# A softplus by a sigmoid in place of a polynomial, one ScalarE-made state in place of two, and projections and decays moved within a step

### Which function is being tuned?

```python
dt = jax.nn.softplus(dt_r @ dt_w + dt_b)
A = -jnp.exp(A_log)

def step(h, inp):
    u_t, dt_t, B_t, C_t = inp
    h = jnp.exp(dt_t[..., None] * A) * h + (dt_t * u_t)[..., None] * B_t[:, None, :]
    y_t = jnp.einsum('bds,bs->bd', h, C_t)
    return (h, y_t)
```

### What does the change do?

The correction of the softplus is 2 * sigmoid(-|x| - ln 2) in place of the polynomial, at full width, by the larger of the two; the logarithm now takes 1 - 2^-23 as its added constant. ScalarE computes the sigmoid, with a table load before and after it, then exponential and logarithm at full width in slot 8; VectorE has one operation of full width, in slot 11, whose inputs and output are in SBUF. GpSimd makes dt and dt*u at full width. OWNS is (8,): state 12 is now made as the others are. In slots 7 and later ScalarE's decays stand ahead of the projections' evictions; the projections stand a slot earlier, and the two of dt (slots 6 and 7) ahead of the sum of that slot. Cut to its core:

```diff
-OWNS = (8, 12)
+OWNS = (8,)
...
-        OWN_LOADS, OWN_INPUTS = ((2, 8), (4, 8))
+        OWN_LOADS, OWN_INPUTS = ((2,), (4,))
...
 # GpSimd
-                nc.gpsimd.tensor_tensor(dt[m.par][:, cols], relu[:, cols], logs[:, cols], ALU.add).then_inc(ph.dt, 1)
+                nc.gpsimd.tensor_tensor(dt[m.par][:], relu, logs[:], ALU.add).then_inc(ph.dt, 1)
...
-                dt_slots = (10, 11)
-                step_slots = (11, 12)
+                dt_slot, step_slot = 11, 12
...
 # ScalarE
-                ahead = {0: (1, 2), 1: (3,), 2: (4, 5), 3: (6,)}
-                ahead.update({s: (s + 2,) for s in range(5, NS - 2)})
+                ahead = {0: (1, 2), 1: (3, 4), 2: (5,)}
+                ahead.update({s: (s + 2,) for s in range(4, NS - 2) if s != 9})
...
+                    if s == 7:
+                        act.wait_ge(ph.pre_mm, U_MM * (m.n + 1))
+                        act.wait_ge(ph.us, 2 * m.n + 2)
+                        nc.scalar.activation(absx, both_banks, ACT.Abs, bias=bias)
+                        nc.scalar.activation(relu, both_banks, ACT.Relu, bias=bias).then_inc(ph.pre_ev, 1)
...
-                def log_parts(m, s):
-                    if s in (8, 9):
...
+                def log_parts(m, s, current):
+                    if s == 8:
+                        act.preload_act_table_set(SIGMOID)
+                        act.wait_ge(ph.pre_ev, U_EV * (m.n + 1))
+                        if not m.m1:
+                            act.wait_ge(ph.bcx, m.n + 1)
+                        nc.scalar.activation(sig, absx, ACT.Sigmoid, bias=minus_ln2, scale=-1.0).then_inc(ph.sig, 1)
+                        act.preload_act_table_set(LN_EXP)
+                        if current is not None and current.m1:
+                            decay(current, 11)
+                        wait(act, ph.dt, m.n)
+                        nc.scalar.activation(logs[:], absx, ACT.Exp, scale=-1.0).then_inc(ph.ex, 1)
+                        act.wait_ge(ph.ex, m.n + 1)
+                        nc.scalar.activation(logs[:], logs[:], ACT.Ln, bias=one_c).then_inc(ph.ln, 1)
...
+                        if q.m1 and s >= 7:
+                            for t in ahead.get(s, ()):
+                                decay(q, t)
...
 # TensorE
-                    if s in (2, 3):
+                    if s in (1, 2):
...
-                    if s in (5, 6):
+                    if s in (4, 5):
...
-                    if s in (7, 8):
+                    if s in (6, 7):
...
+                        early = left > 0 and s in (6, 7)
...
+                            if h == 0 and early:
+                                before(q + 1, s, left > 1 and (q + 2).m1)
                             if lag:
                                 sum_states(*lag, h)
...
 # VectorE
-                    if j == 0:
-                        nc.vector.scalar_tensor_tensor(out=qbank, in0=qbank, scalar=REST, in1=ex, op0=ALU.add, op1=ALU.mult).then_inc(ph.poly, 1)
-                    if j == 1:
-                        nc.vector.scalar_tensor_tensor(out=ln, in0=qbank, scalar=1.0 / 3.0, in1=ln, op0=ALU.mult, op1=ALU.min).then_inc(ph.poly, 1)
+                def log_part(m):
+                    dve.wait_ge(ph.ln, m.n + 1)
+                    dve.wait_ge(ph.sig, m.n + 1)
+                    nc.vector.scalar_tensor_tensor(out=logs[:], in0=sig, scalar=2.0, in1=logs[:], op0=ALU.mult, op1=ALU.max).then_inc(ph.log, 1)
...
-                mid_steps = {11: 1, 12: 3}
-                end_steps = {10: 0, 11: 2}
+                log_slot = 11
```

More of the change, by code:

```diff
@@ L1 @@
+import math
 from contextlib import ExitStack
@@ L28 @@
 LN_EXP = "natural_log_exp_and_others"
+SIGMOID = "sigmoid_and_others"
 SILU = "silu_and_others"
@@ L138, in fed @@
     return PLAIN * q.n + plain_upto(s)
-HALF_B = -0.75
-REST = 3.0 - HALF_B ** 2
-ABOVE_ONE = 1.0 + 2.0 ** -23
+BELOW_ONE = 1.0 - 2.0 ** -23
+LN_2 = math.log(2.0)
 def build(nc, a, out):
@@ L170, in build @@
         cst = sb("cst", [P, 4])
-        eps_c, one_c, half_b, eps2_c = cst[:, 0:1], cst[:, 1:2], cst[:, 2:3], cst[:, 3:4]
+        eps_c, one_c, minus_ln2, eps2_c = cst[:, 0:1], cst[:, 1:2], cst[:, 2:3], cst[:, 3:4]
         gate_of = sb("gate_of", [P, E])
@@ L215, in build @@
             raw = sb("raw", [P, 3, L], to=st)
-            absx, relu, expx = raw[:, 0, :], raw[:, 1, :], raw[:, 2, :]
+            absx, relu, sig = raw[:, 0, :], raw[:, 1, :], raw[:, 2, :]
             dt = [sb(f"dt{p}", [P, L], to=st) for p in range(2)]
@@ L280, in build @@
         banks = (pbank, qbank)
+        both_banks = psum[:, 6:8, :].rearrange("p a b -> p (a b)")
         fbank, lbank, tbank = psum[:, 0, :], psum[:, 1, 0:2 * E * 4], psum[0:E * CH8, 1, 2 * P:3 * P]
@@ L329, in __init__ @@
                 self.c_in = [of(f"c_in{p}") for p in range(4)]
-                self.us, self.ex, self.ln = of("us"), of("ex"), of("ln")
+                self.us, self.sig, self.ex, self.ln = of("us"), of("sig"), of("ex"), of("ln")
                 self.m_mm, self.m_ev, self.sq, self.rstd, self.xp = of("m_mm"), of("m_ev"), of("sq"), of("rstd"), of("xp")
                 self.gsq, self.grs = of("gsq"), of("grs")
-                self.poly_in = of("poly_in")
                 self.b_row, self.own_b, self.own_a = of("b_row"), of("own_b"), of("own_a")
-                self.dbu, self.scan, self.y1, self.poly, self.dt, self.dtu = (
-                    of("dbu"), of("scan"), of("y1"), of("poly"), of("dt"), of("dtu"))
+                self.dbu, self.scan, self.y1, self.log, self.dt, self.dtu = (
+                    of("dbu"), of("scan"), of("y1"), of("log"), of("dt"), of("dtu"))
                 self.pads = of("pads")
@@ L342, in build @@
         ph = Scans()
-        U = 8
-        OWN_LOADS, OWN_INPUTS = ((2, 8), (4, 8))
+        U_MM, U_EV = 8, 7
+        OWN_LOADS, OWN_INPUTS = ((2,), (4,))
         def g_par(s):
@@ L397, in load_pre @@
             def load_pre(m):
-                wait(sp, ph.pre_ev, U * ((m + -2).n + 1))
+                wait(sp, ph.pre_ev, U_EV * ((m + -2).n + 1))
                 carry_wait(sp, passed)
@@ L418, in block_rows @@
                     src = image_of(R, m)
-                wait(sp, ph.pre_mm, U * ((m + -2).n + 1))
+                carry_wait(sp, passed)
+                wait(sp, ph.pre_mm, U_MM * ((m + -2).n + 1))
                 carry_wait(sp, passed)
@@ L565, in _ @@
             nc.gpsimd.memset(cst[:, 0:1], EPS).then_inc(consts, 1)
-            nc.gpsimd.memset(cst[:, 1:2], ABOVE_ONE).then_inc(consts, 1)
-            nc.gpsimd.memset(cst[:, 2:3], HALF_B).then_inc(consts, 1)
+            nc.gpsimd.memset(cst[:, 1:2], BELOW_ONE).then_inc(consts, 1)
+            nc.gpsimd.memset(cst[:, 2:3], -LN_2).then_inc(consts, 1)
             nc.gpsimd.memset(cst[:, 3:4], EPS2).then_inc(consts, 1)
@@ L653, in split, with step, scaled_step @@
                     nc.gpsimd.tensor_tensor(lo, b_rest[:], mid, ALU.subtract).then_inc(ph.b_split, 1)
[L655 to L662, removed]
-                    nc.gpsimd.tensor_tensor(dt[m.par][:, cols], relu[:, cols], logs[:, cols], ALU.add).then_inc(ph.dt, 1)
[L665 to L672, removed]
+                def step(m):
+                    pool.wait_ge(ph.log, m.n + 1)
+                    wait(pool, ph.da, decays(m + -1))
+                    wait(pool, ph.own_a, len(OWNS) * (m.n - 1))
+                    nc.gpsimd.tensor_tensor(dt[m.par][:], relu, logs[:], ALU.add).then_inc(ph.dt, 1)
+                def scaled_step(m):
+                    pool.wait_ge(ph.dt, m.n + 1)
+                    pool.wait_ge(ph.us, 2 * m.n + 1)
+                    wait(pool, ph.dbu, PLAIN * (m.n - 1))
+                    nc.gpsimd.tensor_tensor(dtu[m.par][:], dt[m.par][:], us[m.par][:, 0, :], ALU.mult).then_inc(ph.dtu, 1)
                 def gated(m):
@@ L700, in scan_part @@
                 pool.sem_inc(ph.res, B)
-                in_slot = 6
+                in_slot = 7
                 split_slot = 9
-                dt_slots = (10, 11)
-                step_slots = (11, 12)
+                dt_slot, step_slot = 11, 12
                 def body(q, first, left):
@@ L708, in body @@
                         split(q)
-                        for h in range(2):
-                            step(q, h)
-                            scaled_step(q, h)
+                        step(q)
+                        scaled_step(q)
                     for s in range(NS):
@@ L719, in body @@
                             split(q + 1)
[L720 to L723, removed]
+                        if left > 0 and s == dt_slot:
+                            step(q + 1)
+                        if left > 0 and s == step_slot:
+                            scaled_step(q + 1)
                         if left > 1 and s == in_slot and (q + 2).m1:
                             block_in(q + 2)
-                        if not first and s == (13 if (q + -1).m1 else 15):
+                        if not first and s == 15:
```

(131 more changed lines are left out.)

### What did one profiled run look like?

One profiled execution on the slowest core, in us unless ns is written; L12 is line 12 of the kernel. 1 busy time (PEld: TensorE's weight loads), 2 busy tenths in 40 slices (PEclk: granted clock), 3 DMA queues, 4 the chain that ended last, 5 costly groups with the idle time before them and its releaser, 6 DMA issues.

```text
span 4049.3 us, 39813 instructions
## 1 busy us (share of the span) xinstructions
PE 3429.0 (85%) x9168; PEld 1316.6 (33%) x9168; DVE 3733.9 (92%) x2710; ACT 2315.7 (57%) x2754; POOL 3414.1 (84%) x1914
## 2 busy tenths in 40 slices
PE   3888888888888888888888888888888888876888
PEld 1333333333333333333333333333333333332222
DVE  3999999999999999999999999999999999995556
ACT  2444444454666665666656666666666666644565
POOL 3999999999999999999999999999999999992000
PEclk8999999999999999999999999999999999998999
DMA  5555556665656555565555565555556555552322
GB/s 159 187 201 199 194 194 202 200 195 189 210 183 197 192 193 198 186 199 194 191 196 191 192 199 192 191 197 189 197 193 192 197 188 195 199 180 95 121 98 93
DMA packets 268491, 745.08 MB, mean 184 GB/s; under 512 B 57888, under 2 KB 76064, under 8 KB 268288
## 3 DMA queue, kind: packets, MB, share of 16 engines
q1 hardware_dynamic: 268416, 744.22, 55.6%
HBM read 687.79 MB, written 22.74 MB: 175 GB/s over the span
## 4 chain that ended last, share of the span: by engine, by line
PE 34%; issue 21%; POOL 20%; DVE 12%; DMA 6%; ACT 4%; SPq 1%; POOLq 1%; DVEq 0%; ACTq 0%
PE psum L1100 19%; POOL prod L630 14%; PE psum L1120 6%; DVE psum L1386 4%; DVE hst L1399 3%; PE psum L1088 3%; DMA bc_rows<-rows 3%; DVE hst L1396 2%; DMA b_cols<-bc_rows 2%; PE psum L1297 2%; PE psum L1110 2%; PE psum L1286 1%; ACT y L907 1%; POOL dtu L672 1%; POOL dt L663 1%
## 5 line engine op out<-in xcount | busy, mean ns | idle before, releaser
L630 POOL TENSOR_TENSOR prod<-hst,c_sb 128x1024 f32<-128x1024 f32 x1024 | 2401.3, 2355 | 190.5 <-PE psum L1100 134.6
L1100 PE MATMUL psum<-prod,ident 128*128 128x512 f32 x4096 | 1983.9, 607 | 294.8 <-POOL prod L630 252.5
L1399 DVE TENSOR_TENSOR_SCAN hst<-dA,psum 128x1024 f32<-128x1024 f32 x896 | 2048.3, 2286 | 28.9
L1386 DVE TENSOR_TENSOR psum<-dtu,psum 128x1024 f32<-128x1024 f32 x896 | 1083.6, 1209 | 34.9 <-PE psum L1088 31.0
L1100 PEld LDWEIGHTS psum<-prod,ident 128*128 128x128 f32 x4096 | 749.7, 190 | 1107.8 <-issue 555.3
L790 ACT ACTIVATE dA<-dt,wpost 128x1024 f32<-128x1024 f32 x672 | 756.4, 1142 | 311.5 <-POOL dt L663 189.3
L1088 PE MATMUL psum<-bcp,select 128*128 128x512 bf16 x1792 | 538.2, 382 | 193.1 <-DVE hst L1399 132.4
L1120 PE MATMUL psum<-xin,wpre 128*128 128x512 f32 (+1 forms) x960 | 395.3, 616 | 25.9 <-DMA xin<-R 23.2
L1088 PEld LDWEIGHTS psum<-bcp,select 128*128 128x128 bf16 x1792 | 144.2, 97 | 793.6 <-issue 347.5
L834 ACT ACTIVATE raw<-psum 128x512 f32<-128x512 f32 x128 | 75.9, 595 | 520.6 <-PE psum L1120 520.6
L642 POOL TENSOR_TENSOR own_in<-dtu,b_row 128x1024 f32<-128x1024 f32 x128 | 302.1, 2360 | 0.1
(11 more groups left out here) (159 smaller groups left out, 2545.0 us busy)
## 6 DMA issues: line engine op xcount, KB each, us to landing
c_sb<-bc_rows SPq DMA_DIRECT2D x1024, 512.0 KB, 3.8
b_row<-bc_rows SPq DMA_DIRECT2D x128, 512.0 KB, 4.7
gbc<-gate_rows SPq DMA_DIRECT2D x64, 512.0 KB, 7.8
xin<-stage SPq DMA_DIRECT2D x192, 128.0 KB, 4.0
wpre<-wall_dram_m SPq DMA_DIRECT2D x48, 322.0 KB, 5.1
xin<-R SPq DMA_DIRECT2D x64, 128.0 KB, 3.5
bc_rows<-rows SPq DMA_DIRECT2D x64, 128.0 KB, 4.1
wpre<-wall_dram_m SPq DMA_DIRECT2D x16, 386.0 KB, 4.5
```

The source lines that it names most:

```text
L630: nc.gpsimd.tensor_tensor(prod[g_par(s)][:], hst[s % 4][:], c_sb[s % 4][:], ALU.mult).then_inc(ph.prod, 1)
L1100: i = nc.tensor.matmul(ypsum[:, h, :], ident[:], prod[g_par(s)][:, h * HL:(h + 1) * HL], start=(s == 0), stop=(s == NS - 1))
L1386: nc.vector.tensor_tensor(bbc_flat[g_par(s)], dtu[q.par][:], bbc_flat[g_par(s)], ALU.mult).then_inc(ph.dbu, 1)
L1399: nc.vector.tensor_tensor_scan(hst[s % 4][:], dA[s % 4 if q.m1 else q.par][:], bbc_flat[g_par(s)], 0.0, ALU.mult, ALU.add).then_inc(ph.sca ...
```

### How fast was the old version?

| | |
|---|---|
| time, median of 3 runs | 4046.32 us (4045.28 to 4049.77) |
| profiled execution: time, span | 4051.41 us, 4049.3 us |
| VectorE busy | 3733.9 us (92%) |
| TensorE matmul busy | 3429.0 us (85%) |
| GpSimd busy | 3414.1 us (84%) |
| ScalarE busy | 2315.7 us (57%) |
| granted TensorE clock, mean | 0.981 |

### What was predicted before the run?

The prediction took VectorE to bound the scans: -0.5 - 0.3 + 1.5 = +0.7 us a step, times 64 about 45 us, less some steps that find GpSimd idle, giving 4085 us, range 4000 to 4135.

### What happened to the run time?

New time over old: 1.0119, so slower.

The changed kernel took 4096.96 us (median of 4 runs, 4095.87 to 4098.16) against 4046.29 us (also the median of 4) for the kernel before: a ratio of 1.0119, 95% interval 1.0107 to 1.0131. It is 1.2% slower.

What follows compares the result with a forecast made beforehand.

Steps and rivals of the forecast that it cites:

- VectorE bounds the scans: In the scans VectorE sets the pace, busy 392.6 of 400 us, as long as nobody makes it wait longer.
- Left by itself VectorE's work falls by 0.5 us a step: In each of 64 scan steps VectorE loses 2.94 us and gains 2.42 us: 0.5 us less, 33 us in all.
- The waits for broadcasts go: GpSimd loses a 2.35 us product, which may remove VectorE's small waits: 0.47 us a step at most, counted as 0.3.
- The operation with two SBUF inputs waits out GpSimd's product: VectorE's new softplus instruction is held by the GpSimd product in flight: 1 to 2 us a step, say 1.5.
- ScalarE's sigmoid and table loads and the earlier projections are hidden: ScalarE has slack for a sigmoid and two table loads; TensorE's projections one slot earlier should stay hidden: no time added.
- Both terms: Per scan step: a loss of 1.5 us from VectorE held by GpSimd, and a gain of 0.8 us from everything else.
- the forecast 0.7 us: Net growth of each scan step: -0.5 - 0.3 + 1.5 = +0.7 us, times 64 about 45 us.

### Why the time went up, and where the prediction was right

The main cause: VectorE's one softplus operation of a step reads both inputs from SBUF while GpSimd runs a product out of SBUF, and VectorE is held inside the instruction until that product is over. It takes 3.22 to 3.25 us in 41 of the 64 steps, and 2.98 us in twelve early ones where the product began 0.25 us earlier against it, in place of 1.22 us; in both cases it ends 1.08 us behind the product's end. VectorE sets the pace of the scans, 396.6 of 400 us busy, so the 2.0 us a step are paid in full. Two kernels show it, each with one half of the condition taken away: with one input moved to PSUM (and the correction left out) the operation took 1.23 us beside the same product, and the kernel 4005.9 us; with the inputs left in SBUF and GpSimd's product put behind it, 1.22 us and 3991.37 us. The changed kernel took 4096.96 us.

The Trainium skill, page "SBUF — State Buffer", section "Who interferes with whom", says that a VectorE instruction with two SBUF inputs contends with a GpSimd instruction that reads SBUF, and that one with at most one SBUF input, outside the 2-port performance modes, doesn't; these runs agree with both (3.23 us against 1.23 us beside a product of 2.35 to 2.37 us). It also says that the order of issue decides who is blocked: this agrees with the step at 1091 us of the changed kernel, where VectorE came first, and a GpSimd operation of 0.43 us took 1.28 us.

Point by point:

- VectorE bounds the scans: right for the changed kernel. There it was busy 396.60 of 400 us, and 2.01 us less in one of its operations made the step 2.01 us shorter. In the kernel before it was so only in part: there VectorE waited for broadcasts, 31.0 us in all, that came late as TensorE waited for GpSimd's products.
- Left by itself VectorE's work falls by 0.5 us a step, from four half-width operations and a wait for the logarithm less, and one full-width operation and one input term more: about right. With GpSimd's product out of the way a step takes 54.87 us, against 55.27 us for a step of before that waits for no broadcast: 0.40 us less.
- The waits for broadcasts go, taken at 0.3 us: right in kind and too small. After the change the multiply's idle time is 0.0 us. The waits were 0.48 us a step over all 64, and over the last 47 steps they made a step about 0.64 us longer. The kernel before with state 12 alone made as the others lost all but 1.0 us of them too and took 4057.69 us, so it is this part of the change that ended them, most likely by the product of 2.35 us that GpSimd no longer makes; the order of projections and decays was there as before. A slower VectorE is not needed for it: with the hold taken away, at 54.87 us a step, they were gone as well.
- The operation with two SBUF inputs waits out GpSimd's product, 1 to 2 us a step, say 1.5: the mechanism was right, the term too small for most steps. It measured 2.01 us in 41 steps, 1.76 us in twelve of the first, and nothing to 0.1 us in eight. The prediction had the operation come 1.2 us after the scan that releases the product. It came 1.03 us after that scan's end (2050.76 to 2051.79 us), but GpSimd, busy with its small operations, began the product only 0.83 us after it (2051.59 us). So the product is just 0.2 us old in nearly every step, and almost the whole 2.35 us is paid.
- ScalarE's sigmoid and table loads and the earlier projections are hidden: right for the steps, as VectorE waited for neither after its first scan. Ahead of the first scan, where nothing overlaps, the start moved from 91.61 to 95.30 us, 3.7 us that the sum did not have. Of these 1.9 us is GpSimd's dt and dt*u at full width, for which VectorE waits 4.9 us in place of 3.0 us; the rest I did not split. The kernel with state 12 alone changed started at 92.0 us.

Over all 64 steps the scans took 3575.0 us before and 3622.1 us after, from first start to last end, and 3514.4 us with GpSimd's product put behind the softplus operation. So the hold cost 107.7 us, 1.68 us a step with the steps that escape counted in, and everything else gained 60.6 us, 0.95 us a step. The forecast had 1.5 and 0.8 us. Both terms were too small, by nearly as much (0.18 and 0.15 us), and they work against each other: net the scans grew by 0.74 us a step against the forecast 0.7 us. So it is in part luck that the forecast of 4085 us came within 12 us of the measured 4097 us. The 3.7 us at the start are met by 3.7 us less behind the last scan (382.7 to 379.0 us). The kernel before with state 12 made as the others has 378.1 us there, so this too comes with that part of the change; why is open.

Left open: what the moved projections and decays are worth by themselves, and with them two moves on GpSimd (the block's input from slot 6 to 7, the residual from slot 13 to 15). No run changed them alone, and with state 12 alone made as the others VectorE shows no wait in the steps that they could have ended.

### What carries over to other kernels?

Where VectorE and GpSimd are both busy, look at each VectorE operation for how many of its inputs lie in SBUF. A second one can cost the rest of a GpSimd instruction, and the profile books it as busy time of VectorE and not as a wait (3.23 us busy, 0.0 us idle here), so compare the operation's mean with another of the same size. The cure need not be another operand place: ordering GpSimd's next product behind the operation cost nothing here, as GpSimd had slack (it was busy 355 of 400 us), and turned 1.2% slower into 1.4% faster.

### What did the runs show of the hardware that was not expected?

The hold goes both ways: VectorE's operation of 1.22 us ended 1.08 us behind the end of the product that had begun before it, whether that had begun 0.20 or 0.45 us earlier; and a GpSimd operation of 0.43 us took 1.28 us when VectorE's 1.33 us operation had begun 0.34 us ahead of it. And VectorE's full-width multiply gave way to a following scalar_tensor_tensor after 1.12 us by starts (2050.67 to 2051.79 us), where a scan follows it after 1.24 us; but 1.40 us when a semaphore on the multiply stands between (2007.95 to 2009.35 us).
